# Gated attention on one core: key and value folding split in halves, gate sums broadcast in four parts

### Which function is being tuned?

```python
q = (x @ Wq.T).reshape(b, t, H, S)
k = (x @ Wk.T).reshape(b, t, H, S)
v = (x @ Wv.T).reshape(b, t, H, HD)
g = -softplus(x @ Wg.T + bg)
lam = softplus((x @ Wdl.T).reshape(b, t, H, LV) + Lparam)
G = cumsum(g, axis=1)                       # the gate sums
scores = einsum('bthd,bshd->bhts', q, k) * scale
decay = exp(where(mask, Gh[:, :, :, None] - Gh[:, :, None, :], -inf))
lamw = einsum('bthl,tsl->bhts', lam, lvl_oh)  # weight by dyadic distance t - s
A = scores * decay * lamw
y = einsum('bhts,bshd->bthd', A, v).reshape(b, t, H * HD)
out = y @ Wo.T + x                          # then a layer norm
```

### What does the change do?

Folding is made of 32 half items (512 columns each) in a new order: the key halves of tokens 0 to 511, the value halves of tiles 0 to 3, then the key halves of tokens 512 to 1023 and the value halves of tiles 4 to 7. The first 24 halves (first batch) or 10 halves (second batch) are made before the first tile; the others inside the first four tiles of the batch, 2, 2, 2, 2 and 4, 5, 6, 7 of them, with the loop over heads of these tiles written out on TensorE and ScalarE. Early halves rotate over 6 PSUM banks, late ones over banks 1 and 3, all of the late ones evacuated by ScalarE. The gate sums are broadcast in four chunks of tiles instead of two. The rows by distance of tile 1 are made ahead of tile 0 and stored ahead of the second chunk.

```diff
-        GB_CHUNKS = [(0, 1), (1, NI)]
+        GB_CHUNKS = [(0, 1), (1, 2), (2, 4), (4, NI)]
...
-        def prep_items(b):
-            items = [("kz", h) for h in range(H)]
-            items += [("v", j) for j in range(NI)]
-            return items
+        PREP = [("kz", h, 0) for h in range(H)] + [("v", j, c) for j in range(4) for c in range(2)]
+        PREP += [("kz", h, 1) for h in range(H)] + [("v", j, c) for j in range(4, NI) for c in range(2)]
+        NPREP = len(PREP)
+        EARLY = [24, 10]
+        LATE = [[2, 2, 2, 2], [4, 5, 6, 7]]
...
-        GATE_SUMS_AT, GATE_ROWS_AT = 3, 4
+        GATE_SUMS_AT, GATE_ROWS_AT = 6, 8
...
+        def prep_bank(n):
+            b, r = divmod(n, NPREP)
+            return bank(r % 6 if r < EARLY[b] else 1 + 2 * (r % 2))
+        def late_items(T, it):
+            b, i = divmod(T, NI)
+            if i >= 4:
+                return []
+            first = NPREP * b + EARLY[b] + sum(LATE[b][:i])
+            share = lambda k: (LATE[b][i] * k + 3) // 4
+            return list(range(first + share(it), first + share(it + 1)))
...
             sums_everywhere(0, 0)
             load_distances(0)
-            for chunk in range(1, len(GB_CHUNKS)):
+            store_distances(1)
+            sums_everywhere(0, 1)
+            load_distances(1)
+            for chunk in range(2, len(GB_CHUNKS)):
                 sums_everywhere(0, chunk)
-            for T in range(1, NT):
+            for T in range(2, NT):
                 store_distances(T)
                 load_distances(T)
                 if T == NI:
...
+                if i < 4:
+                    for it in range(H // 2 - 1):
+                        heads(it)
+                        for n in late_items(T, it):
+                            prep(n)
+                else:
+                    with pe.Fori(0, H // 2 - 1) as it:
+                        heads(it)
+                for n in late_items(T, H // 2 - 1):
+                    prep(n)
...
             for b in range(NB):
-                prep(b)
-
-                prep_wait(pe, (b + 1) * NPREP)
+                for r in range(EARLY[b]):
+                    prep(NPREP * b + r)
+
+                prep_wait(pe, NPREP * b + EARLY[b])
...
                         for k in range(2):
                             quantise(0, "w", k)
+                            if k == 0:
+                                distance_row(1)
...
-                        if it == 0 and T + 1 < NT:
+                        if it == 0 and 0 < T < NT - 1:
                             distance_row(T + 1)
```

More of the change, by code:

```diff
@@ L191, in build @@
         lnb_added = sem("lnb_added")
-        def prep_items(b):
-            items = [("kz", h) for h in range(H)]
-            items += [("v", j) for j in range(NI)]
-            return items
-        NPREP = len(prep_items(0))
+        PREP = [("kz", h, 0) for h in range(H)] + [("v", j, c) for j in range(4) for c in range(2)]
[3 more added lines that the diff above has]
+        LATE = [[2, 2, 2, 2], [4, 5, 6, 7]]
         LG_BANK = [4, 5, 0, 1]
-        GATE_SUMS_AT, GATE_ROWS_AT = 3, 4
+        GATE_SUMS_AT, GATE_ROWS_AT = 6, 8
         def prep_on_act(n):
-            return n < NPREP or n % 2 == 0
+            b, r = divmod(n, NPREP)
+            return b == 0 or r >= EARLY[b] or r % 2 == 0
         def prep_wait(eng, count):
@@ L212, in prep_wait, with prep_dest, b_of @@
                 eng.wait_ge(prep_ev[1], count - on_act)
-        def prep_dest(b, kind, k):
+        def prep_dest(kind, k, c):
             if kind == "kz":
-                return KZ[:, k, :]
-            return V[:, k, :]
+                return KZ[:, k, BANK * c:BANK * c + BANK]
+            return V[:, k, BANK * c:BANK * c + BANK]
+        def prep_bank(n):
+            b, r = divmod(n, NPREP)
+            return bank(r % 6 if r < EARLY[b] else 1 + 2 * (r % 2))
[6 more added lines that the diff above has]
+            return list(range(first + share(it), first + share(it + 1)))
+        def b_of(T):
+            return T // NI
         def nhalf(i):
@@ L736, in gate_rows @@
                 nc.tensor.transpose(bank(6, P), GT[:], ident).then_inc(gr_psum, 1)
[L738 to L764, removed]
@@ new lines, in prep @@
+            def prep(n):
+                b, r = divmod(n, NPREP)
+                kind, k, c = PREP[r]
+                if n == GATE_SUMS_AT:
+                    gate_sums()
+                if n == GATE_ROWS_AT:
+                    gate_rows()
+                if n == 0:
+                    pe.wait_ge(lg_v, 1)
+                elif n == 2:
+                    pe.wait_ge(wprod_ev, 4)
+                if r == 0 and b > 0:
+                    pe.wait_ge(weighted, 2 + NI * H * b)
+                if r >= EARLY[b]:
+                    prep_wait(pe, n - 1)
+                elif r >= 6:
+                    prep_wait(pe, n - 5)
+                if kind == "kz":
+                    x0 = b * SEQ + BANK * c
+                    mm(prep_bank(n), MT[:, k, :], XNT[:, x0:x0 + BANK], start=True, stop=True).then_inc(prep_psum, 1)
+                else:
+                    T = b * NI + k
+                    mm(prep_bank(n), XNT[:, P * T:P * T + P], NW[:, BANK * c:BANK * c + BANK],
+                       start=True, stop=True).then_inc(prep_psum, 1)
@@ L813, in attend, with heads @@
                 mm(bank(6 + T % 2, D), XNT[:, P * T:P * T + P], ident, start=True, stop=False, skip_group_check=True)
-                with pe.Fori(0, H // 2 - 1) as it:
+                if 0 < i < 4:
+                    prep_wait(pe, NPREP * b_of(T) + max(EARLY[b_of(T)], H + 2 * i + 2))
+                def heads(it):
                     for k in range(2):
@@ L819, in attend @@
                         values(T, it, k)
+                if i < 4:
[3 more added lines that the diff above has]
+                            prep(n)
+                else:
+                    with pe.Fori(0, H // 2 - 1) as it:
+                        heads(it)
+                for n in late_items(T, H // 2 - 1):
+                    prep(n)
                 for k in range(2):
                     weighted_transposes(T, H // 2 - 1, k)
+                    if i == 3 and k == 0:
+                        prep_wait(pe, NPREP * (b_of(T) + 1))
                     if i < NI - 1:
@@ L1322, in evac, with prep @@
                     nc.scalar.copy(AT[:, k, BANK * hf:BANK * hf + w], bank(4 + bk, w)).then_inc(tr_ev[bk], 1)
-            for b in range(NB):
[L1325 to L1334, removed]
+            def prep(n):
+                b, r = divmod(n, NPREP)
+                if n == GATE_ROWS_AT:
+                    gate_rows()
+                if prep_on_act(n):
+                    if r == 0 and b > 0:
+                        act.wait_ge(values_done, 2 + NI * H * b)
+                    act.wait_ge(prep_psum, n + 1)
+                    nc.scalar.copy(prep_dest(*PREP[r]), prep_bank(n)).then_inc(prep_ev[0], 1)
+            for b in range(NB):
+                for r in range(EARLY[b]):
+                    prep(NPREP * b + r)
+                prep_wait(act, NPREP * b + EARLY[b])
                 for k in range(2):
@@ L1338, in _, with heads @@
                     T = b * NI + i
-                    with act.Fori(0, H // 2 - 1) as it:
+                    def heads(it):
                         for k in range(2):
@@ L1342, in _ @@
                             evac(T, it, k)
+                    if i < 4:
+                        for it in range(H // 2 - 1):
+                            heads(it)
+                            for n in late_items(T, it):
+                                prep(n)
+                    else:
+                        with act.Fori(0, H // 2 - 1) as it:
+                            heads(it)
+                    for n in late_items(T, H // 2 - 1):
+                        prep(n)
                     for k in range(2):
@@ L1773, in _ @@
                             quantise(0, "w", k)
-                for r, (kind, k) in enumerate(prep_items(b)):
+                            if k == 0:
+                                distance_row(1)
+                for r in range(EARLY[b]):
                     n = b * NPREP + r
@@ L1780, in _ @@
                         dve.wait_ge(prep_psum, n + 1)
-                        nc.vector.tensor_copy(prep_dest(b, kind, k), PS[:, 1024 * (n % 3):1024 * (n % 3) + 1024]).then_inc(prep_ev[1], 1)
-                prep_wait(dve, (b + 1) * NPREP)
+                        nc.vector.tensor_copy(prep_dest(*PREP[r]), prep_bank(n)).then_inc(prep_ev[1], 1)
+                prep_wait(dve, NPREP * b + EARLY[b])
                 for k in range(2):
```

### What does the profiler show before the change?

The page is one execution under the profiler, slowest core; times in us unless marked ns, Lnnn a source line. Parts: engine busy times, 40 slices in busy tenths (PEclk is TensorE's granted clock), DMA queues, the critical chain, the costliest instruction groups (busy, mean ns, idle before and its releaser), DMA issues. The chain is left out here.

```text
span 1254.3 us, 19876 instructions
## 1 busy us (share of the span) xinstructions
PE 1033.0 (82%) x6123; PEld 602.0 (48%) x6123; DVE 954.2 (76%) x2438; ACT 649.7 (52%) x1083; POOL 511.4 (41%) x745
## 2 busy tenths in 40 slices
PE   6868989997888994765699999999998656877767
PEld 4456777745667773553222222232222335664545
DVE  5449997738999764978799999999999399671650
ACT  3535455423544542232368898878888513523332
POOL 1226544205654421556444654533557146103330
PEclk9979999998999998886579999999999879888879
DMA  6654222334422201000000001000111000000001
GB/s 172 165 172 129 74 68 67 80 122 135 134 68 68 68 0 64 1 0 1 1 1 18 18 1 35 18 34 18 45 56 36 24 1 1 1 1 1 1 1 34
DMA packets 53367, 60.53 MB, mean 48 GB/s; under 512 B 2042, under 2 KB 48034, under 8 KB 53284
## 3 DMA queue, kind: packets, MB, share of 16 engines
q1 hardware_dynamic: 53284, 59.51, 15.6%
HBM read 40.56 MB, written 18.94 MB: 47 GB/s over the span
## 5 line engine op out<-in xcount | busy, mean ns | idle before, releaser
L1917 DVE TENSOR_REDUCE BIG<-PS 128x1 f32<-128x512 f32 x512 | 319.3, 683 | 28.1 <-PE PS L987 26.6
L1423 ACT ACTIVATE MID<-PS 128x1024 f32<-128x1024 f32 x193 | 192.0, 1025 | 37.3 <-PE PS L997 35.6
L2144 POOL TENSOR_TENSOR MID<-MID 128x256 f32<-128x256 f32 (+1 forms) x128 | 101.5, 796 | 243.0 <-ACT MID L1308 219.3
L987 PE MATMUL PS<-MID 64*128 64x512 bf16 x512 | 165.4, 404 | 7.7 <-DVE BIG L1917 3.3
L771 PE MATMUL PS<-BIG,XNT 128*128 (+4 forms) x384 | 152.9, 510 | 2.5 <-DVE BIG L1781 1.4
L800 PEld LDWEIGHTS PS<-BIG,MID 128*128 128x128 f32 x1152 | 142.9, 197 | 14.6 <-issue 8.1
L800 PE MATMUL PS<-BIG,MID 128*128 (+1 forms) x1152 | 145.8, 282 | 0.2 <-ACT MID L1322 0.2
L1305 ACT ACTIVATE MID<-BIG,GT 128x128 f32 (+13 forms) x112 | 81.1, 724 | 122.8 <-DVE MID L1712 122.2
L997 PE MATMUL PS<-MID 64*128 64x512 bf16 x512 | 126.1, 388 | 2.8 <-ACT MID L1423 2.1
L790 PE MATMUL PS<-CST,MID 128*128 128x128 f32 x576 | 90.1, 285 | 44.9 <-DVE MID L1744 43.8
L1322 ACT COPY MID<-PS 128x512 f32<-128x512 f32 (+3 forms) x192 | 84.5, 474 | 71.7 <-PE PS L790 71.2
(11 more groups left out here) (303 smaller groups left out, 1898.1 us busy)
## 6 DMA issues: line engine op xcount, KB each, us to landing
skew<-MID SPq DMA_DIRECT2D x16, 1024.0 KB, 4.7
MID<-skew SPq DMA_DIRECT2D x16, 1024.0 KB, 5.4
BIG<-sums SPq DMA_DIRECT2D x2, 3584.0 KB, 27.4
MT<-in_L_ffn_up_weights SPq DMA_DIRECT2D x5, 512.0 KB, 3.8
NW<-in_L_ffn_down_weights SPq DMA_DIRECT2D x5, 512.0 KB, 3.6
NW<-in_L_ffn_up_weights SPq DMA_DIRECT2D x4, 512.0 KB, 3.7
MT<-in_L_ffn_down_weights SPq DMA_DIRECT2D x4, 512.0 KB, 3.6
skew<-CST SPq DMA_DIRECT2D x2, 512.0 KB, 4.5
```

The costliest lines, as they stand in the source:

```text
L987: mm(d_bank(D_AT[e]), Q1T[u % 2][rows, h // 2, P * i:P * i + P], KT[u % 2][rows, h // 2, BANK * c:BANK * c + BANK], start=True, stop=True) ...
L1423: nc.scalar.activation(PSLOT[n % NP], slot, ACT.Exp).then_inc(a_left, 1)
L1917: nc.vector.reduce_max(MX[:, u % 2, i, h, c:c + 1], d_bank(n), AX.X).then_inc(d_left, 1)
L2144: ptt(E[:, k, c:c + w], E[:, k, c:c + w], WN[:, T % 2, bass.ds(h, 1), 256 - w:256].rearrange("p o s -> p (o s)"), ALU.mult).then_inc(ew_re ...
```

### How long did it take before?

| What | Value |
|---|---|
| median of 3 runs | 1253.46 us |
| profiled execution, its own time | 1256.23 us |
| its span in the trace | 1254.3 us |
| PE / DVE / ACT / POOL busy | 82% / 76% / 52% / 41% |
| mean granted clock of TensorE | 0.913 of full speed |
| first batch: broadcast of tile 0's gate sums issued, then landed after | 39.06 us, 15.1 us |
| first batch: broadcast of tiles 1 to 7 landed, after issue | 28.6 us |
| rows by distance of tile 1: stored, reloaded (issue) | 60.63 us, 71.47 us |
| rows by distance of tile 9: stored, reloaded (issue) | 285.80 us, 290.51 us |
| reload of such rows, issue to landing, median of 16 | 5.4 us |

### What happened to the run time?

The kernel now needs 0.89% more time.

The changed kernel takes 1264.30 us, the median of 4 runs (1263.54 to 1266.21), beside 1253.72 us before (4 runs): 10.6 us more, a ratio on record of 1.0089 with a 95% interval of 1.0071 to 1.0106. The profiled execution took 1263.78 us, with a span of 1262.0 us; before it was 1256.23 and 1254.3 us. That profiled execution of before lies some 2.5 us above the median, so the two spans differ by 7.7 us only, which has to be kept in mind where positions in the two traces are compared.

A forecast was written before the change was run, and what follows sets the result against it. The prediction took the in-order DMA queue to set the tiles after each batch's first: +13 us (tile 2), +1 (tile 9), +5 (late folding), less about 6 (shorter last broadcasts), gives +13: 1266 us, range 1247 to 1282.

The forecast's parts named there:

- the win in front of tile 8: Second batch: ten of 32 halves stay in front, so tile 8 starts near 263 us instead of 281.8, 19 us earlier.
- the first batch would start no earlier, and tile 1 get its rows as before: First batch: tile 0's gate sums land only at about 54 us; tile 1 gets its rows near 77 us.
- a broadcast costs some 12 us whatever its piece size: DMA queue: each gate-sum broadcast of 1024 pieces takes some 12 us, as 512 KB and 3584 KB ones did.
- extra queue time of 24 us per batch: DMA queue: four broadcasts per batch instead of two add about 24 us, ahead of the next tile's store and reload.
- the 12 us which the prediction gave in brackets: DMA queue: only 12 us more per batch if the wider pieces run at the rate of the large broadcast.
- 5 us of the late folding would show: Second batch, tiles 8 to 11: of 19 us of TensorE folding moved there, 5 us show, the rest falls into idle time.
- the rival story: Rival of the follow-up experiments: folding beside the tiles costs TensorE and ScalarE more than it hides; no chance given.
- 13 us for tile 2: First batch: tile 2's rows arrive near 106 us instead of 93.2, behind the two later broadcasts; 13 us lost.
- 1 for tile 9: Second batch: tile 9's rows arrive near 297 us, before 296.3; counted as +1 us.
- 6 for shorter wide broadcasts: Taken off the sum: about 6 us, since the last two broadcasts may be shorter than 12 us.
- The way to the other side: Wide broadcasts take 4 and 7 us, tile 9 starts at 286, late folding hides: 1243 us; chance of faster overall 0.19.

### Why was the prediction right, and where it was wrong?

The prediction said 1266 us, slower; the changed kernel took 1264.30 us, beside 1253.72 before. The path was right, the sizes on it were not.

**The main cause** of the slower kernel is the broadcast of the gate sums in four parts instead of two. They share one DMA queue with the store and the reload of each tile's rows by distance, and these now wait behind them. With the sums broadcast in two parts again and all else kept, the changed kernel took 1245.32 instead of 1264.30 us; with the four parts put alone into the kernel before, it took 1268.63 instead of 1253.34 us. What the same transfers would cost with the store and the reload on a queue of their own was not tried.

**That the win in front of tile 8 would be waited away at tile 9: right in kind, too strong in size.** The prediction said that folding only 10 of 32 halves ahead of the second batch would bring its first tile, tile 8, forward by 19 us, and that tile 9 would get its rows as late as before, so that all 19 us would be waited away. From the start of the second batch's folding to the first scores it was 9.6 us instead of 29.1. Then tile 9's rows, stored at 274.95 us, landed at 293.27 us, 18.3 instead of 4.7 us, and the compute engines stood all but idle for 14.5 us. Of the 19.4 us won, 13.5 were given back within one tile (10.9 us ahead of before at tile 8, 2.6 us behind at tile 9). Tile 9 came as late as before only because the whole batch had started 8.6 us late; counted from the start of the batch it was 5.9 us early.

The Trainium skill, "DMA: Bandwidth & Descriptors", section "Queues, rings and completion order", says that each DMA engine consumes the descriptors of one queue in ring order. By that rule a transfer issued late waits for what was issued ahead of it; the trace agrees, with the 18.3 us above for a store of 1 MB and with 4.7 us for the same store when two parts alone had been queued, and had landed.

**That the first batch would start no earlier, and tile 1 get its rows as before: right.** The first clamp of tile 0 waited 7.05 us for the gate sums and began at 54.0 us instead of 55.1; tile 1 started on GpSimd at 77.77 us, before at 77.20.

**That a broadcast costs some 12 us whatever its piece size: wrong, and this step was mis-sized.** It came from two transfers that each took about 12 us, one of 512 KB at 45 GB/s and one of 3584 KB at full rate (12.3 us in the prediction; 12.8 us when the 0.5 us between the two issues is counted), and was stretched over the sizes between. The prediction's extra queue time of 24 us per batch was 14.6 us: in the second batch the four parts took 41.2 us from first issue to last landing, the two parts 26.6 us. Where no store joined the four parts they took 37.5 us (four parts alone put into the kernel before) and 38.8 us (all folding done first), an extra of 11 to 12 us. That is the 12 us which the prediction gave in brackets for wide parts as fast as the large one. Taking the second small part away saved 11.3 us of queue (3 parts against 2), while the cut of the remaining 3 MB into 1 and 2 MB cost only 3.3 us. So tile 2 came 6.4 us later, not 13. The kernel with three parts bears this out: 1257.66 us, where a fixed price per part had asked for 1254. The prediction's own sum is also uneven here: 24 us behind 267 is 291, and it went on with 288.

**That 5 us of the late folding would show: right for the second batch, but the first batch was left out.** Folding beside the tiles stretched tiles 9 to 11 by 5.7 us, of which some 1.1 us go with the pause. The sum put the 8 halves folded late in the first batch, two in each of its tiles 0 to 3, at nothing; tiles 2 and 3 took 2.8 us longer than before. All folded first, with the four parts kept, the kernel took 1266.03 us, so against 1264.30 the late folding about pays for itself, and the rival story, that it is what made the kernel slower, is refuted.

**The sum.** The prediction added 13 us for tile 2, 1 for tile 9, 5 for late folding, and took off 6 for shorter wide broadcasts: +13, to 1266 us. In positions of the trace it was +6.4 at tile 2 and +2.2 more by the start of the second batch, then -5.9 from there to the start of tile 9 (19.4 won, 13.5 waited), then +5.7 to the end of tile 11: +8.4, of which 7.7 remain at the end of the span. The terms for tiles 2 and 9 were 13.5 us too high together; the 6 us taken off undid half of that, and the first batch's folding that was left out some more. That the total came within 2 us of the measured time is therefore luck in part.

**The way to the other side**, wide parts at the large one's byte rate, with tile 9 at 286 us and 1243 us in all, did not come, but its premise was the nearer one. The last two parts landed 8.3 and 7.8 us after the one ahead of them in the changed kernel, and 7.1 and 7.5 us with all folding done first, where that rate asks for 4 and 7 us. Counted from the start of the batch as before, tile 9 came at 290.3 us, between the 286 of this way and the 297 of the forecast. What it left out is the 6.4 us lost at tile 2 and the folding beside the tiles of both batches. A queue without the two extra parts does give that picture: tile 9 at 278.3 us and 1245.32 us.

### What carries over to other kernels?

Where many transfers go through one queue, price a split by what is issued behind it and not only by what gets its data sooner. Here each tile's store and reload, 1 MB each and on the path, wait for parts of the gate sums, the last of which only the fifth tile of the batch needs. Before splitting a broadcast, look in the trace at the rate of its smallest part: a part with an eighth of the bytes took 13.8 us, the other seven eighths 12.8 us behind it. And when work is moved off a stretch, read what the stretch had been hiding: before, the last broadcast landed at 267.5 us and the next tile's store came only at 285.80 us, so the long folding left the queue 18.3 us to spare. That is why four parts in the kernel before cost nothing at tile 9 (a wait of 3.30 us for its rows beside 3.39) and 14.5 us at tile 1.

### What did the runs show of the hardware?

- A broadcast from DRAM to 128 partitions in pieces of 512 bytes (512 KB in all) took 13.6 to 15.4 us from issue to landing. Before the change the core moved 41 GB/s with a DMA busy share of 0.32 while it was under way (241 to 254 us), and 262 GB/s with a share of 0.81 in the next 14 us, when the broadcast in pieces of 3584 bytes ran. A plain 1 MB reload in pieces of 1024 bytes takes 5.4 us, with up to about 400 GB/s in its best slices. What makes the small broadcast slow was not tried.
- The Trainium skill, "DMA: Bandwidth & Descriptors", section "Bandwidth", advises to batch transfers to at least 1 MiB. This case agrees in direction: 4 MB of broadcasts took 26.6 us in two parts, 37.9 in three and 41.2 in four.
- The issue itself takes longer when more is queued: two broadcasts were issued in 0.99 us, three in 7.11 us and four in 19.30 us, the fourth alone 11.5 us. In the changed kernel's second batch this held nothing up, as the issue was over at 268.8 us and tile 9's store came at 274.95.
- The pause costs a little beyond its length. Across the 14.5 us of idling TensorE's granted clock was 0.54 of the full 2.4 GHz, near its lower level of 1.2 GHz, after 1.00 in tile 8, and in the 18 us after it 0.80. With two parts, where tile 9 waited 3.84 us for its rows, the like 18 us had 0.90. The first group of four 512-column folding matmuls in tile 9 took 2.56 us after the pause and 1.97 us there, later ones 1.88 us in both. From the start of tile 9 to the end of tile 11 the two kernels differ by 1.1 us.
